# Linear attention and the entry of the experts, issued batch by batch

## The chip, the cores and the metric

The kernel runs on one core of a Trainium2 chip. The metric is the device time in microseconds of one execution. The engines named here are TensorE (PE, with its weight loads as PEld), VectorE (DVE), ScalarE (ACT), GpSimd (POOL) and SyncE (SP, which issues DMAs).

## The reference, cut to what matters

The program is a small perceiver with two batches of 128 tokens of width 128. It has six residual steps, each on a layer norm of x. Steps four to six are a cross attention over a context of 2048 rows, a linear attention, and a mixture of experts. Only the last two are touched:

```python
# linear attention: 16 heads of width 8, 64 features a head
q_prime = relu(einsum('bhtd,hdm->bhtm', q, proj))
k_prime = relu(einsum('bhtd,hdm->bhtm', k, proj))
context = einsum('bhtm,bhtmd->bhtd', q_prime, cumsum(k_prime * v))
norm    = einsum('bhtm,bhtm->bht', q_prime, cumsum(k_prime))
x = x + (context / (norm + 1e-6)) @ Wout.T + bout
# experts: 32 experts of width 64, the best 8 of each token, and one shared expert
aff   = sigmoid(LN(x) @ Wr + br)
top_w = top8(aff) / sum(top8(aff))
x = x + shared(LN(x)) + sum_e w[e] * (silu(LN(x) @ Wg[e] + bg) * (LN(x) @ Wu[e] + bu)) @ Wd[e] + ...
```

## The kernel before, in words

Each engine runs an instruction list written out by hand, and semaphores order them. PSUM has eight banks of 512 columns, and every bank has a fixed use at each time. Both batches lie side by side in most tiles: `xnT` is [128, 2, 128], and `xf` is its flat view of 256 columns.

The linear attention works through masked scores: instead of cumulative sums, for each head the product k' q' of [tokens x tokens] is formed, its future part is removed, and it is multiplied with ones (the norm) and with the values. In order on TensorE:

1. `norm_T(3, ...)` transposes the normalised rows of each batch, and ScalarE copies them to `xnT`. Projections to q and k (L1411) follow for both batches at once, 256 columns each, and the values (L1413).
2. `features(p)` (L1421) for eight pairs of heads: 32 rows of q and k against a block of `pbd`, 512 columns (q and k of both batches), one PSUM bank each. ScalarE evicts pairs 0 to 3 (L714) and VectorE pairs 4 to 7 (L994).
3. `forbid_future` (L1425) writes minus a huge number over the future half of a score bank, for the half that ScalarE evicts with Relu. `pairs(b, ph)` (L1432) adds eight score multiplies on 64 rows. VectorE's half is multiplied by `causal` (L999), ScalarE's goes through Relu (L718).
4. `attend_heads` (L1246): 16 multiplies into 32-column strips of one bank, once with ones and once with the masked values `vm`, which GpSimd builds (L484). ScalarE adds 1e-6 (L722), VectorE takes the reciprocal (L1003) and multiplies (L1007).
5. `residual(5, b)` (L1260) puts x plus bias in PSUM, the output projection (L1467) adds to it.
6. Layer norm 5: statistics on VectorE (L762, L763), the power on GpSimd (L438), the scaling on VectorE (L774), the transposes on TensorE (L1075), the copies on ScalarE (L552).
7. Router logits (L1484) start from the bias rows (L1475); sigmoid (L730), top 8 and the weights on VectorE, their transpose (L1516), ScalarE's copy (L743). SyncE stores the weights to `wscr` and loads them back broadcast over 64 partitions into `big`, in three pieces (`W_LOADS`), of which the last serves experts' chunks 7 to 16.
8. `gate_up(n)` (L1496, L1497) for chunk n of two experts, silu (L738), `gated` (L1032), the product with the broadcast weights `weighed` (L1040), `down(n)` (L1506). `gate_up` runs up to 11 chunks ahead of `down`.

`keep_clock` (L1098) is a multiply whose result is not used; it keeps TensorE active while it would wait. In steps 2 to 5 both batches advance together.

Of the kernel before, what the change touches and what calls it, by code (L numbers as in the profile page):

```python
# [12 lines left out]
B = 2  # L13
T = 128
# [39 lines left out]
XNT_BANKS = [(6, 7), (0, 7), (0, 7), (4, 7), (2, 1)]  # L54
X_BANKS = {2: (2, 3), 3: (2, 3), 4: (2, 3), 5: (3, 7)}
# [6 lines left out]
def perceiver(nc, a, out):  # L62
    with ExitStack() as ctx:
# [121 lines left out]
        def pair_bank(b, u, ph):  # L185
            return 4 * b + 2 * u + ph

        def pair_rows(b, u, ph):
            slot = 4 * (2 * u + ph)
            return pTv[:, b, slot:slot + 4, :]  # L190

# [96 lines left out]
        e_k_ready = sem("e_k_ready")  # L288
# [259 lines left out]
        def _(act):  # L548
            def xnT_copy(k):
# [153 lines left out]
            for u in range(UNITS):  # L703
# [4 lines left out]
            xnT_copy(3)  # L708
            act.wait_ge(e_qk_psum_ready, 1)
            nc.scalar.activation(qk1[:, 0, :], PS[:, 0, 0:B * T], ACT.Identity,  # L710
                                 bias=vcol[:, V_Q1:V_Q1 + 1]).then_inc(e_q_ready, 1)
            for p in (0, 2, 1, 3):
                act.wait_ge(e_feat_psum_ready, 4 * (p % 2) + 4)
                nc.scalar.activation(feat[:, p, :, :].rearrange("p q t -> p (q t)"), PS[:, p, :], ACT.Relu).then_inc(e_feat_act_ready, 1)  # L714
            for ph in range(2):
                for b in range(B):
                    act.wait_ge(e_pair_psum_ready, 4 * ph + 2 * b + 2)
                    nc.scalar.activation(pair_rows(b, 0, ph), PS[:, pair_bank(b, 0, ph), :].rearrange("p (h t) -> p h t", h=4),  # L718
                                         ACT.Relu).then_inc(e_masked_act_ready, 1)
            for b in range(B):  # L720
                act.wait_ge(e_norm_ready, b + 1)
                nc.scalar.activation(qt[b][:, 0:T], PS[:, 4 * b + 1, 0:T], ACT.Identity,  # L722
                                     bias=norm_eps[:, 0:1]).then_inc(e_norm_safe, 1)

# [5 lines left out]
            nc.scalar.activation(aff[:, :, :], PS[:, 6, 0:B * E].rearrange("p (b e) -> p b e", b=B), ACT.Sigmoid).then_inc(f_affinity_ready, 1)  # L730
# [20 lines left out]
        def _(dve):  # L751
# [235 lines left out]
            dve.wait_ge(e_qk_psum_ready, 2)  # L987
            v.tensor_scalar(qk1[:, 1, :], PS[:, 1, 0:B * T], vcol[:, V_Q1 + 1:V_Q1 + 2], None, ALU.add).then_inc(e_k_ready, 1)
            dve.wait_ge(e_v_psum_ready, 1)
            v.tensor_tensor(v0[:, :, :], PS[:, 5, 0:B * D].rearrange("p (b d) -> p b d", b=B),  # L990
                            rowb[:, RB_V1:RB_V1 + 1, :].broadcast_to([T, B, D]), ALU.add).then_inc(e_v_ready, 1)
            for p in (4, 6, 5, 7):
                dve.wait_ge(e_feat_psum_ready, 4 * (p % 2) + 4)
                v.tensor_scalar(feat[:, p, :, :].rearrange("p q t -> p (q t)"), PS[:, p, :], 0.0, None,  # L994
                                ALU.max).then_inc(e_feat_dve_ready, 1)
            for ph in range(2):
                for b in range(B):
                    dve.wait_ge(e_pair_psum_ready, 4 * ph + 2 * b + 2)
                    v.tensor_tensor(pair_rows(b, 1, ph), PS[:, pair_bank(b, 1, ph), :].rearrange("p (h t) -> p h t", h=4),  # L999
                                    causal[:, None, :].broadcast_to([128, 4, T]), ALU.mult).then_inc(e_masked_dve_ready, 1)  # L1000
            for b in range(B):
                dve.wait_ge(e_norm_safe, b + 1)
# [555 lines left out]
```

## Time and profile before

| | us |
|---|---|
| median of 3 runs | 215.18 (215.16 to 215.62) |
| the profiled execution | 215.5 |
| its span, first to last instruction | 213.7 |
| TensorE busy | 206.2 (96%) |
| VectorE busy | 164.5 (77%) |
| ScalarE busy | 152.1 (71%) |
| GpSimd busy | 112.3 (53%) |
| mean granted TensorE clock | 1.000 |

Times in the rows are microseconds from the start of the span. The linear attention runs from about 167 to 183.5, layer norm, router and the experts from there to the end. A busy share near 100% tells that an engine always had an instruction in it, not that its instructions were packed as tightly as they could be; the distance between the starts of successive groups tells that.

### The profile page before, as it was taken

Reading aid. Unit: us, or ns where it says so; the run is one execution under the profiler, and the core shown is the slowest. Engines: PE = TensorE matmul, PEld = TensorE weight load, DVE = VectorE, ACT = ScalarE, POOL = GpSimd, SP = SyncE. Lnnn points to the kernel's source line nnn. Section 1 sums busy time; section 2 is a strip of 40 time slices with the busy share of each in tenths; the row PEclk is TensorE's granted clock in tenths of the full one; section 3 lists DMA queues with packets and bytes.
Section 4 is the critical chain, followed back from the end, with each engine's and each line's share of the span. In section 5 each row is a group of like instructions: output and inputs, shape, how many; then the busy total and the mean of one; then the engine's idle time right before and its main releaser. Section 6 shows DMA issues by size and latency. Waiting matters only on the chain.

```text
span 213.7 us, 5201 instructions
## 1 busy us (share of the span) xinstructions
PE 206.2 (96%) x1680; PEld 141.6 (66%) x1680; DVE 164.5 (77%) x378; ACT 152.1 (71%) x683; POOL 112.3 (53%) x168
## 2 busy tenths in 40 slices
PE   7999999999899899999999999999999999999995
PEld 6568973674896465566556556655666668778984
DVE  3385858569379989999999999999996476654754
ACT  2356166529689999999999999999997155375320
POOL 4770036300567689889897768787776160100000
PEclk9999999999999999999999999999999999999999
DMA  5945009955910354598799532421000000006910
GB/s 118 364 115 124 7 1 255 206 136 159 288 48 20 87 130 102 126 207 160 179 163 252 135 100 78 117 67 41 2 2 3 0 3 0 3 6 174 192 29 25
DMA packets 38488, 22.58 MB, mean 106 GB/s; under 512 B 4889, under 2 KB 37310, under 8 KB 38334
## 3 DMA queue, kind: packets, MB, share of 16 engines
q1 hardware_dynamic: 38318, 22.20, 42.7%
q8 instruction: 13, 0.21, 0.5%
q14 instruction: 13, 0.11, 0.2%
q10 hardware_dynamic: 144, 0.07, 0.1%
HBM read 17.63 MB, written 4.36 MB: 103 GB/s over the span
## 4 chain that ended last, share of the span: by engine, by line
PE 61%; ACT 20%; DMA 8%; issue 5%; DVE 2%; SPq 2%; POOL 1%; ACTq 0%; DVEq 0%
ACT arena L698 13%; PE PS L1341 10%; PE PS L1362 8%; PE PS L1348 7%; DMA big<-wscr 5%; ACT arena L689 4%; PE PS L1246 4%; PE PS L1146 3%; PE PS L1111 3%; PE PS L1089 3%; PE PS L1078 3%; PE PS L1506 2%; DMA cx<-in_ctx_dram 2%; PE PS L1432 2%; PE PS L1194 2%
## 5 line engine op out<-in xcount | busy, mean ns | idle before, releaser
L935 DVE TENSOR_REDUCE mD<-PS 128x4 fp32r<-128x512 f32 x128 | 82.8, 672 | 3.8 <-PE PS L1341 2.3
L698 ACT ACTIVATE arena<-PS 128x128 f32<-128x128 f32 x256 | 78.3, 461 | 0.0
L698 ACT ACTIVATION_READ_ACCUMULATOR arena<-PS 128x1 f32 x256 | 73.8, 394 | 0.0
L1341 PE MATMUL PS<-qst,kst 128*128 128x512 f32 x128 | 54.9, 433 | 1.2 <-ACT arena L698 1.0
L689 ACT ACTIVATE arena<-PS 128x512 f32<-128x512 f32 x64 | 49.0, 766 | 0.4 <-PE PS L1348 0.4
L529 POOL TENSOR_TENSOR half<-arena 128x512 f32<-128x512 f32 x31 | 39.8, 1283 | 13.7 <-ACT arena L689 13.4
L1348 PE MATMUL PS<-mD,minus_r 128*128 128x512 f32 x128 | 43.9, 382 | 0.3 <-DVE mD L935 0.3
L1341 PEld LDWEIGHTS PS<-qst,kst 128*128 128x128 f32 x128 | 23.8, 187 | 22.7 <-issue 8.9
L1362 PE MATMUL PS<-arena,vs 128*32 128x256 f32 x512 | 34.1, 385 | 0.1
L1348 PEld LDWEIGHTS PS<-mD,minus_r 128*128 128x128 f32 x128 | 24.0, 188 | 4.7 <-DVE mD L935 1.8
L438 POOL TENSOR_TENSOR rstd<-mv,mhalf 128x1 f32<-128x1 f32 x12 | 6.5, 552 | 34.9 <-DVE mv L763 34.8
L536 POOL TENSOR_TENSOR quart<-half 128x256 f32<-128x256 f32 x31 | 22.6, 730 | 0.1
L1362 PEld LDWEIGHTS PS<-arena,vs 128*32 128x32 f32 x512 | 13.4, 109 | 14.0 <-issue 7.5
L522 POOL TENSOR_TENSOR vs<-big,rz 128x128 f32<-128x128 f32 x32 | 13.1, 408 | 5.2 <-DVE rz L951 3.1
L738 ACT ACTIVATE arena<-PS,vcol 128x256 f32<-128x256 f32 (+1 forms) x17 | 8.1, 474 | 8.4 <-PE PS L1497 8.3
L501 POOL TENSOR_TENSOR big<-big,rowb 128x512 f32<-128x512 f32 x8 | 10.2, 1281 | 7.0 <-ACT big L570 7.0
L940 DVE TENSOR_REDUCE z<-quart 128x8 f32<-128x256 f32 x31 | 12.7, 410 | 0.3 <-POOL quart L536 0.3
L1032 DVE SCALAR_TENSOR_TENSOR arena<-PS,vcol,arena 128x256 f32<-128x256 f32 (+1 forms) x17 | 8.2, 483 | 5.2 <-ACT arena L738 5.2
L484 POOL TENSOR_TENSOR vm<-v,onesm 128x128 f32<-128x128 f32 x16 | 6.7, 457 | 6.5 <-DVE v L990 3.3
L1496 PE MATMUL PS<-xnT,cxT 128*128 128x256 f32 x32 | 9.7, 386 | 0.0
L1497 PE MATMUL PS<-xnT,cxT 128*128 128x256 f32 x32 | 9.5, 379 | 0.0
L1506 PE MATMUL PS<-wd,arena 128*128 128x128 f32 x64 | 8.9, 281 | 0.1
(216 smaller groups left out, 328.5 us busy)
## 6 DMA issues: line engine op xcount, KB each, us to landing
kst<-kscr SPq DMA_DIRECT2D x64, 128.0 KB, 3.0
kscr<-khi SPq DMA_DIRECT2D x8, 256.0 KB, 3.4
kscr<-arena SPq DMA_DIRECT2D x8, 256.0 KB, 3.6
big<-wscr SPq DMA_DIRECT2D x2, 640.0 KB, 9.5
cx<-in_ctx_dram SPq DMA_DIRECT2D x4, 256.0 KB, 4.6
cx<-in_ctx_dram SPq DMA_DIRECT2D x1, 1024.0 KB, 7.1
big<-wscr SPq DMA_DIRECT2D x2, 256.0 KB, 4.4
wxq<-in_L_xattn_Wq_dram SPq DMA_DIRECT2D x4, 64.0 KB, 4.0
```

Of the source, the lines that this page charges most:

```text
L501: nc.gpsimd.tensor_tensor(rows, rows, rowb[:, RB_XV:RB_XV + 1, :].broadcast_to([128, 4, D]), ALU.add).then_inc(v_biased_ready, 1)
L522: nc.gpsimd.tensor_tensor(vs[:, t % TSLOTS, :, :].rearrange("p g (h d) -> p (g h) d", h=GH), vx[:, t // NT, t % NT, :].rearrange("p (h d) ...
L529: nc.gpsimd.tensor_tensor(half[:, t % 2, :, :, :], ex[:, t % TSLOTS, 0:G:2, :, 0:T // 2], ex[:, t % TSLOTS, 0:G:2, :, T // 2:T], ALU.add). ...
L536: nc.gpsimd.tensor_tensor(quart[:, t % TSLOTS, :, :, :], half[:, t % 2, :, :, 0:T // 4], half[:, t % 2, :, :, T // 4:T // 2], ALU.add).the ...
L689: nc.scalar.activation(ex[:, t % TSLOTS, k % G, :, :].rearrange("p h t -> p (h t)"), PS[:, k % SBANKS, :], ACT.Exp, scale=SCALE).then_inc( ...
L698: last = nc.scalar.activation(ex[:, t % TSLOTS, k % G, h, :], PS[:, k % SBANKS, T * h:T * h + T], ACT.Exp, scale=SCALE, accum_out=z[:, t % ...
L935: v.tensor_reduce(mD[:, k % MSLOTS, :], PS[:, k % SBANKS, :].rearrange("p (h t) -> p h t", h=GH), AX.X, ALU.max).then_inc(d_max_ready, 1)
L940: v.tensor_reduce(z[:, t % TSLOTS, 0:G:2, :], quart[:, t % TSLOTS, :, :, :], AX.X, ALU.add).then_inc(d_sums_ready, 1)
L1341: mm(PS[:, k % SBANKS, :], kst[:, t // 2 % KPAIRS, G * (t % 2) + g, :], qst[:, t // NT, g, :, :].rearrange("p h t -> p (h t)"), start=True ...
L1348: mm(PS[:, k % SBANKS, :], minus_r[:, :], mD[:, k % MSLOTS, :, None].broadcast_to([128, GH, T]), start=False, stop=True, skip_group_check= ...
L1362: last = mm(PS[32 * g:32 * g + 32, heads_bank(t // NT, part), 2 * T * part:2 * T * part + 2 * T], vs[:, t % TSLOTS, g, :], ex[:, t % TSLOT ...
L1506: last = mm(PS[:, 6 + b, 0:D], hidden[:, n, T * b:T * b + T] if n else hidden[0:I + E, 0, T * b:T * b + T], wd[:, n - 1, :] if n else wds[ ...
```

## The change

Batch 0 and batch 1 no longer advance together through steps 1 to 6. The sizes computed are the same; multiplies over both batches are split in two halves of 128 columns (projections) or 256 columns (features). Specifically:

- `e_project(b)`, `features(b, j)`, `forbid_future(b, ph)` and `pairs(b, ph)` are issued per batch; features of batch 0 stand on both sides of the transpose of batch 1. The banks are assigned per batch (`E_BANKS`, `E_NORM_BANK`, `E_OUT_BANK`), and one features bank holds q and k of two pairs of one batch.
- ScalarE makes batch 0's q and k, ScalarE and VectorE batch 1's q and k; VectorE copies batch 1's `xnT`.
- The value projection moves behind all features. The heads of batch 0 are applied between score groups of batch 1; the norm multiplies of batch 1 are issued in two halves around `project_out(0)`.
- The router's bias rows and a `keep_clock` stand ahead of `project_out(1)`. The router is issued per batch, and gate and up of chunks 0 to 2 are issued for batch 0's columns around batch 1's transpose, and for batch 1's columns behind its router multiply. Before, two chunks stood ahead of the weights' transpose, now three.
- Of the `keep_clock` multiplies two of 512 columns and two of 128 are gone, and one of 128 columns is added ahead of `project_out(1)`.

The core of it on TensorE:

```diff
             norm_T(3, (0,))
-            keep_clock(wT[:, 0:4, :].rearrange("p n o -> p (n o)"), 1)
-            keep_clock(wT[:, 0, :], 3)
-            norm_T(3, (1,))
-            pe.wait_ge(xnT_ready, 8)
-            for i in range(2):
-                mm(PS[:, i, 0:B * T], wT[:, 4 + i, :], xf, start=True, stop=True).then_inc(e_qk_psum_ready, 1)
...
-            for ph in range(2):
-                pe.wait_ge(e_feat_act_ready, 2 * ph + 1)
-                forbid_future(0, 0, ph)
-                pe.wait_ge(e_feat_dve_ready, 2 * ph + 1)
-                forbid_future(1, 0, ph)
-                pe.wait_ge(e_feat_act_ready, 2 * ph + 2)
-                pe.wait_ge(e_feat_dve_ready, 2 * ph + 2)
-                for b in range(B):
-                    pairs(b, ph)
+            keep_clock(wT[:, 0, :], 2)
+
+            def e_project(b, banks):
+                for i in range(2):
+                    mm(PS[:, banks[i], 0:T], wT[:, 4 + i, :], xnT[:, b, :], start=True, stop=True).then_inc(e_qk_psum_ready, 1)
+
+            def features(b, j):
+                for n in range(4):
+                    p = 2 * n + j
+                    rows = slice(32 * n, 32 * n + 32)
+                    mm(PS[:, E_BANKS[b][n], 2 * T * j:2 * T * j + 2 * T], pbd[rows, 2 * p:2 * p + 2, :].rearrange("p h m -> p (h m)"),
+                       qk1[rows, :, T * b:T * b + T], start=True, stop=True).then_inc(e_feat_psum_ready, 1)
...
+            pe.wait_ge(xnT_ready, 7)
+            e_project(0, (0, 1))
...
+            features(0, 0)
+            norm_T(3, (1,))
+            features(0, 1)
+            pe.wait_ge(xnT_dve_ready, 1)
+            pe.wait_ge(x_bias_ready, 8)
+            e_project(1, (1, 3))
+            forbid_future(0, 0)
+            pe.wait_ge(e_q_ready, 2)
+            pe.wait_ge(e_k_dve_ready, 1)
+            features(1, 0)
+            features(1, 1)
+            pe.wait_ge(e_feat_dve_ready, 2)
+            for b in range(B):
+                last = mm(PS[:, 0, D * b:D * b + D], xnT[:, b, :], wT[:, 6, :], start=True, stop=True)
+            last.then_inc(e_v_psum_ready, 1)
+            pairs(0, 0)
             pe.wait_ge(e_v_ready, 1)
+            forbid_future(0, 1)
+            pairs(0, 1)
...
+            forbid_future(1, 0)
+            pairs(1, 0)
+            pe.wait_ge(e_masked_act_ready, 2)
+            pe.wait_ge(e_masked_dve_ready, 2)
+            attend_heads(0, E_NORM_BANK[0], head_ones, pair_slot, e_norm_ready)
+            forbid_future(1, 1)
+            pairs(1, 1)
+            pe.wait_ge(e_vmasked_ready, 1)
+            attend_heads(0, E_OUT_BANK[0], head_values, pair_slot, e_out_ready)
+            residual(5, 0)
+            pe.wait_ge(e_masked_act_ready, 4)
+            pe.wait_ge(e_masked_dve_ready, 4)
+            attend_heads(1, E_NORM_BANK[1], head_ones, pair_slot, e_norm_ready, (0, 1))
+            project_out(0)
+            attend_heads(1, E_NORM_BANK[1], head_ones, pair_slot, e_norm_ready, (2, 3))
+            residual(5, 1)
+            attend_heads(1, E_OUT_BANK[1], head_values, pair_slot, e_out_ready)
...
+            keep_clock(wT[:, 0, :], 1, bank=4)
+            project_out(1)
             norm_T(4, (0,))
-            keep_clock(wT[:, 0, :], 1)
-            norm_T(4, (1,))
-            keep_clock(wT[:, 0, :], 2)
-            pe.wait_ge(xnT_ready, 10)
+            keep_clock(wT[:, 0, :], 2, bank=0)
...
+            route(0)
+            first, second = slice(0, T), slice(T, 2 * T)
+            gate(0, first)
+            up(0, first)
+            gate(1, first)
+            norm_T(4, (1,))
+            up(1, first)
+            gate(2, first)
+            up(2, first)
+            route(1)
+            for n in range(3):
+                gate(n, second)
+                up(n, second)
```

## Rows read from the trace of the kernel before

**Rows 1.** Busy time by engine in one stretch, with granted clock (PEclk), DMA share, GB/s.

```profile
core 0: us, PE busy (x) PEld busy (x) DVE busy (x) ACT busy (x) POOL busy (x), PEclk, DMA share, GB/s
171.50:183.50 12.00, 11.96 (x220) 9.50 (x221) 7.97 (x13) 6.68 (x12) 3.35 (x8) 1.00 0.01 3
```

**Rows 2.** The chain that ended last: start, length, what.

```profile
189.69 0.37 ACT arena L743
...
194.88 10.62 DMA big<-wscr
...
205.59 0.44 DVE arena L1040
```

**Rows 3.** The waits after 190, and TensorE's last row in the timeline.

```profile
DVE arena L1040 <- DMA big<-wscr: 3.0, 1, 3.0
...
205.32 5.99 PE L1506 MATMUL PS<-wd,arena 128*128 128x128 f32 x44
```

**Rows 4.** Timeline of TensorE in the linear attention; xN counts passes.

```profile
169.75 1.13 PE L1411 MATMUL PS<-xnT,wT 128*128 128x256 f32 x4 [0.35 <-ACT xnT L552]
...
171.50 2.00 PE L1421 MATMUL PS<-qk,pbd 32*128 32x512 f32 x16 [0.18 <-issue]
173.43 0.74 PE L1425 MATMUL PS<-future_r,minus_r 128*128 128x512 f32 x2
174.19 2.06 PE L1432 MATMUL PS<-big 64*128 64x128 f32 x32
176.18 0.74 PE L1425 MATMUL PS<-future_r,minus_r 128*128 128x512 f32 x2
...
182.57 0.71 PE L1260 MATMUL PS<-xb,ident 128*128 128x128 f32 x4
183.12 0.61 PE L1467 MATMUL PS<-wT,aT 128*128 128x128 f32 x4
183.56 1.02 PE L1098 MATMUL PS<-wT,ident 128*128 128x512 f32 x2
184.52 0.63 PE L1475 MATMUL PS<-brb,causal 1*128 1x32 f32 x4
```

**Rows 5.** Timeline of TensorE in the first self attention, two short windows.

```profile
35.55 0.50 PE L1083 MATMUL PS<-khi,minus_r 128*128 128x512 f32 x1
35.98 0.70 PE L1189 MATMUL PS<-big,q0T 32*128 32x512 f32 x2
...
43.90 0.49 PE L1260 MATMUL PS<-xb,ident 128*128 128x128 f32 x2
44.31 1.08 PE L1246 MATMUL PS<-arena,onesm 128*32 128x128 f32 x32
45.21 1.06 PE L1246 MATMUL PS<-arena,vm 128*32 128x128 f32 x32
46.20 0.49 PE L1260 MATMUL PS<-xb,ident 128*128 128x128 f32 x2
```

**Rows 6.** Timelines of ScalarE, VectorE and GpSimd around the linear attention and layer norm.

```profile
167.51 0.27 ACT L552 COPY xnT<-PS 128x128 f32<-128x128 f32 x1 [3.41 <-PE PS L1075]
...
171.86 3.35 POOL L484 TENSOR_TENSOR vm<-v,onesm 128x128 f32<-128x128 f32 x8 [3.30 <-DVE v L990]
...
172.76 2.48 DVE L994 TENSOR_SCALAR big<-PS 128x512 f32<-128x512 f32 x4 [0.97 <-PE PS L1421]
...
180.06 0.37 ACT L722 ACTIVATE qt<-PS,norm_eps 128x128 f32<-128x128 f32 x1 [0.49 <-PE PS L1246]
...
180.45 1.85 DVE L1003 RECIPROCAL qt<-qt 128x128 f32<-128x128 f32 x2 [0.79 <-ACT qt L722]
...
183.54 0.30 DVE L762 BATCH_NORM_STATS2 st<-PS 128x6 f32<-128x128 f32 x1 [0.55 <-PE PS L1467]
...
185.56 0.27 ACT L552 COPY xnT<-PS 128x128 f32<-128x128 f32 x1 [2.73 <-PE PS L1075]
186.08 0.27 ACT L552 COPY xnT<-PS 128x128 f32<-128x128 f32 x1 [0.25 <-PE PS L1075]
187.06 0.22 ACT L730 ACTIVATE aff<-PS 128x64 f32<-128x64 f32 x1 [0.72 <-PE PS L1484]
```

More of the change, by code:

```diff
@@ L548, in _, with xnT_copy @@
         def _(act):
-            def xnT_copy(k):
-                for b in range(B):
+            def xnT_copy(k, batches=range(B)):
+                for b in batches:
                     act.wait_ge(xnT_psum_ready, B * k + b + 1)
@@ L715, in _, with e_query @@
-            for ph in range(2):
[L716 to L720, printed above, removed]
+            xnT_copy(3, (0,))
+            def e_query(b):
+                act.wait_ge(e_qk_psum_ready, 2 * b + 1)
+                nc.scalar.activation(qk1[:, 0, T * b:T * b + T], PS[:, b, 0:T], ACT.Identity,
+                                     bias=vcol[:, V_Q1:V_Q1 + 1]).then_inc(e_q_ready, 1)
@@ L726, in _ @@
+            e_features(0, 0)
+            e_query(1)
+            e_features(0, 2)
+            e_features(1, 0)
+            e_features(1, 2)
+            e_masked(0, 0)
+            e_masked(0, 1)
+            e_masked(1, 0)
+            e_safe_norm(0)
+            e_masked(1, 1)
+            e_safe_norm(1)
             act.wait_ge(vcol_ready, 1)
@@ L1001, in _ @@
[L1001 to L1014 removed]
+            e_features(1, 3)
@@ L1239, in _, with attend_heads @@
             b_shift(1)
-            def attend_heads(b, bank, weights, slot, done):
-                for c in range(GH):
+            def attend_heads(b, bank, weights, slot, done, columns=range(GH)):
+                for c in columns:
                     for g in range(G):
@@ L1247, in attend_heads @@
                                   start=(c == 0), stop=(c == GH - 1), skip_group_check=True)
-                last.then_inc(done, 1)
+                if columns[-1] == GH - 1:
+                    last.then_inc(done, 1)
             def head_ones(b, h):
@@ L1480, in _, with route @@
-            pe.wait_ge(xnT_ready, 10)
+            keep_clock(wT[:, 0, :], 2, bank=0)
             pe.wait_ge(ld["moe2"], 16 * 5)
             pe.wait_ge(ld["moe"], 16 * 3)
-            for b in range(B):
-                last = mm(PS[:, 6, E * b:E * b + E], xnT[:, b, :], wr[:, :], start=False, stop=True, skip_group_check=True)
-            last.then_inc(f_logits_ready, 1)
+            def route(b):
+                pe.wait_ge(xnT_ready, 8 + b)
+                last = mm(PS[:, 5, E * b:E * b + E], xnT[:, b, :], wr[:, :], start=False, stop=True, skip_group_check=True)
+                if b == B - 1:
+                    last.then_inc(f_logits_ready, 1)
@@ new lines, in gate, with up @@
+            def gate(n, columns):
+                rows = 128 if n else I
+                weights = wg[:, 2 * n - 2:2 * n, :].rearrange("p e i -> p (e i)") if n else wgs[:, :]
+                mm(PS[0:rows, n % FBANKS, columns], weights, xf[:, columns], start=True, stop=True)
+            def up(n, columns):
+                rows = 128 if n else I
+                weights = wu[:, 2 * n - 2:2 * n, :].rearrange("p e i -> p (e i)") if n else wus[:, :]
+                last = mm(PS[0:rows, n % FBANKS, B * T + columns.start:B * T + columns.stop], weights, xf[:, columns],
+                          start=True, stop=True)
+                if columns.stop == B * T:
+                    last.then_inc(f_gate_up_ready, 1)
@@ L1510, in down @@
                         last.then_inc(f_sum_ready, 1)
-            for n in range(2):
-                gate_up(n)
             pe.wait_ge(f_weights_ready, 1)
@@ L1517, in _ @@
             last.then_inc(f_weightsT_psum_ready, 1)
-            for n in range(2, 7):
+            for n in range(3, 7):
                 gate_up(n)
```

155 lines of the change are left out of this document (79 added, 76 removed).

## The prediction

> **What bounds the kernel now.** The time is 215.18 us by the median of three runs; the profiled execution took 215.5, of which 213.7 is the span. All sums below are shifts inside that span, and I add them to 215.18.
>
> I read the chain of waits backwards first, since the change sits in the last fifth of the run. The end is set by a broadcast of the routing weights, not by the experts' matmuls: ScalarE copies the transposed weights at 189.69, they go to DRAM and come back on every partition, the last piece lands at 205.5, and VectorE's first product with it starts at 205.59 [rows 2]. VectorE had stood idle 3.0 us for that landing [rows 3]. TensorE was only just ahead: of the 44 passes in its last row four, from 205.32, need no late piece, so it was free at 205.32 + 0.44 = 205.76 and the first product was there at about 206.0 [rows 3]. So whatever moves the copy at 189.69 moves the end one for one, and expert work done earlier is worth nothing while the broadcast is later.
>
> Next I asked what sets 189.69. From 171.50 to 183.50 TensorE is busy 11.96 of 12.00 us at a granted clock of 1.00 [rows 1]. Its own order of work is the bound there; the dependent steps (layer norm, copies, router) follow once each. So the question is how long TensorE's list is after the change, and when it may start.
>
> The third reading is the price of each block, as the distance from its first start to the next block's. A matrix multiply in this precision is two passes (the forbid_future one is a single pass). Eight pairs of features cost 173.43 - 171.50 = 1.93; sixteen score multiplies on 64 rows 176.18 - 174.19 = 1.99 [rows 4]. Two multiplies on the whole array right after column-tiled heads cost 183.12 - 182.57 = 0.55, the next two of the same shape 183.56 - 183.12 = 0.44 [rows 4]: 0.11 more only because the first follows another shape. Where one residual multiply stands alone between head groups it costs 44.31 - 43.90 = 0.41 instead of 0.22, a head group 45.21 - 44.31 = 0.90 when another follows and 46.20 - 45.21 = 0.99 when the whole array follows [rows 5]. One 512-column pass of forbid_future's kind alone between 32-row multiplies costs 35.98 - 35.55 = 0.43 [rows 5], where two together cost 174.19 - 173.43 = 0.76 [rows 4]. So each change of tile shape costs about 0.1 going out, and another 0.1 on the first pass when it goes to the whole array or to 64 rows. None of these places waits for data.
>
> **The change part by part: until batch 1's features.** Removed: one 512-column and one 128-column keep_clock. Batch 0's normalised rows are copied at 167.51 for 0.27 [rows 6], so e_project(0) starts at 167.83. A consumer starts 0.42 after a two-pass multiply (183.12 to 183.54) [rows 4, 6]; the query activation and then the key activation, both on ScalarE now, take 0.37 each [rows 6], overlapping a little, to 168.94. features(0, 0) starts 169.04, takes 0.52 with the shape's first pass, plus 0.1 to leave it. Only then comes norm_T(3, (1,)), at 169.66. The copy of batch 1 is thus there at 170.25, where before the projections of both could start at 169.75 [rows 4]: batch 1 enters some 0.5 us later. The transpose between two shapes is about 0.25 (the 0.43 above, for a quarter of the columns), features(0, 1) 0.6, so e_project(1) starts at 170.55 and its key is in PSUM at 171.30. (VectorE's copy of xnT, 169.97 to 170.25, is covered by features(0, 1).) VectorE meanwhile reads batch 0's features from 170.66 for 0.69 (a quarter of its 2.48, less overlap) [rows 6], adds batch 1's key bias until 171.67, and features(1, 0) starts at 171.77. forbid_future(0, 0) is hidden in that wait. Before, the features of both batches started at 171.50 [rows 4]. So the overlap has bought exactly batch 0's features and one forbid_future.
>
> **From there TensorE has no gap**, so its list is summed:
> - features of batch 1: a pass of 128 columns takes 0.11 (0.44 for four), so one of 512 takes 0.43, and the eight, four abreast, 4 x 0.43 = 1.72 of their 1.93; half of the 1.72 and all of the rest: 1.07
> - the value projection, now behind the features and between two shapes: 0.55 + 0.09 = 0.64 (before it ran ahead of 171.50)
> - four score groups of eight: 1.99 less eight at 0.11: 1.09 each, 4.36
> - three forbid_future, each alone: 0.43 each, 1.29
> - norm of batch 0, values of batch 0, values of batch 1: 0.99 each, 2.97
> - norm of batch 1 in two halves: 0.55 each, 1.10
> - residual(5, 0), project_out(0), residual(5, 1), each alone: 0.42 each, 1.26
> - the router's bias rows and a keep_clock, now ahead of project_out(1): four passes 0.47 (from [rows 4], where they filled idle time) and two 0.22: 0.69
>
> Sum 13.38, so project_out(1) starts at 185.1, against 183.12 + 0.22 = 183.34 before: 1.8 later. Taking the passes one by one gives 185.04; I keep 185.1. VectorE and ScalarE do not bind behind it: the masked scores of batch 1 are ready at 180.9 against 181.4 needed; batch 1's reciprocal (0.95, half of 1.85) [rows 6] ends at 184.4; its heads wait for TensorE and end at 184.8, which itself hides all but 0.2 to 0.3 of the 0.69. GpSimd's eight masks take 3.35 [rows 6] and end at about 177.4, before 180.0 when they are needed. If that cover were gone, every us would be a us of path.
>
> **The tail gives a little back.** Batch 1's norm no longer queues behind batch 0's. Uncontended it is 0.42 to the statistics (183.54), 2.02 from there to the copy (185.56), 0.27 for the copy [rows 6]: the copy starts 185.1 + 0.42 + 2.02 = 187.54, against 186.08 [rows 6]: 1.46 later. Then six half-batch expert passes stand ahead of route(1), to 188.0, about 0.2 past the copy, but the router has two passes fewer (0.22) and a gap ahead of it is gone: the affinities start at about 188.4 against 187.06 [rows 6], 1.3 to 1.4 later. The top-8 chain, the transposed weights and the store are unchanged, except that TensorE stands ready when the weights come (0.06 won). Copy of the weights: +1.3. The three experts started early spare 0.86 after it, but TensorE would be through at 205.76 + 1.3 - 0.86 = 206.2 with the first late product at 206.0 + 1.3 = 207.3: they are worth nothing. No DMA is moved, added or grown; the broadcast is the same 15.8 us from copy to landing [rows 2].
>
> Forecast: 215.18 + 1.3 = 216.5 us.
>
> **Bounds and the drain.** The unknown is whether the switches cost here what they cost in [rows 4, 5]. The list has 17 changes of shape against 6 in the same stretch before. The 11 extra at 0.1 are 1.1, and seven more first passes (five on the whole array, two on 64 rows) at 0.1 are 0.7. If none of them cost, the shift is 1.3 - 1.8 = -0.5. Upward: if each extra switch waited for the last pass to finish (0.27: the four passes at 182.57 last 0.71 and the last starts 0.55 - 0.11 = 0.44 in, instead of the 0.20 seen), 11 x 0.07 = 0.8 more. The rows sit between, with 0.99 - 0.90 = 0.09 on leaving the heads, and I take their value. The Trainium skill, page "TensorEngine Tiling (Array Packing)", section Key Properties, says that changing the tiling mode drains the engine; the trace agrees in kind, with about 0.09 of the 0.16 that a whole drain would take. By the rule in full the time would be 217.3; by the rows 216.5.
>
> **Rivals.**
> - *The switches are hidden* (faster). All operands are long ready in the new order, so weights might load under the previous shape. For it: [rows 4, 5] hold few cases. Against: in those no data was awaited either. With all 1.8 hidden: 215.18 - 0.5 = 214.7. It turns the sign once more than 1.3 of 1.8 is hidden. Chance 0.10 for a result beyond the no-change band, 0.04 for one inside.
> - *A full drain at each switch*: 217.3, chance 0.08.
> - *The experts' matmuls set the end*, should the broadcast take 1 us less than it did: then TensorE's 206.2 against 206.0 gives 215.4, no measurable change. Against: 3.0 us idle for the DMA [rows 3]. Chance 0.05.
> - *The clock drops*: TensorE now stands idle about 0.7 us near 168.4 and near 189.6, and the 512-column keep_clocks are gone. The granted clock was 1.00 [rows 1], and shorter gaps (0.35 before 169.75 [rows 4]) did not lower it. A pass at 1.2 GHz streams in twice its 0.11, so if 1.5 us of the list ran there it would be 218.0. Chance 0.04.
>
> **How the numbers follow.** The main case has 0.69, its own range 215.8 to 217.1 (0.3 either way on the start of the list, 0.4 on its length). Its low tail inside the band has 0.03. About 0.2% (0.43 us) is what a measurement of this kernel can tell from no change: 214.75 to 215.61. Faster 0.11, same 0.11, slower 0.78. The range that leaves out 0.2 is 214.9 to 217.3, from nearly all switches hidden to the full drain.
>
> **What would show it.** Right: project_out(1) near 185.1, the weights' copy near 191.0, VectorE still idle for the broadcast and longer than 3.0 us, forbid_future alone at about 0.43, TensorE without gaps from 171.8 to 184.8. Wrong: forbid_future followed by its pairs within 0.25 us, features(1, 0) well ahead of 171.5, or VectorE not waiting for the last landing.

## The result, and the profile after

| | before | after |
|---|---|---|
| median (range, executions) | 215.18 us (214.34 to 215.62, 6) | 218.57 us (217.72 to 219.67, 6) |
| ratio, 95% interval | | 1.0157 [1.0122, 1.0192] |
| profiled execution / its span | 215.5 / 213.7 | 218.59 / 216.9 |
| mean granted clock | 1.000 | 1.000 |

The kernel is slower, as forecast, but by 3.4 us and not by 1.3: the time lies above my range. Executions more than 1.5% above the fastest of the same kernel are left out of the medians and ranges below, and the profiled executions of 1, 3 and 10 are themselves among those left out. "Span" is the time from the first to the last instruction; every execution has one on record.

One of the six executions of the changed kernel, the longest (219.67 us), has a mean granted clock of 0.992; the others have 0.999 or 1.000. The median does not rest on it.

Times of one place in the program are, as before, microseconds from the start of the span of the profiled execution. The chain that ended last, of the changed kernel (start, length, what), shows where the forecast was short:

```profile
191.13 0.37 ACT arena L774
191.52 3.03 DMA wscr<-arena
197.90 10.69 DMA big<-wscr
```

ScalarE's copy of the transposed weights, which I had put near 191.0, starts at 191.13 (chain of waits), against 189.69 [rows 2]: 1.44 later. Then comes a length that I had not looked at: from the issue of the store to the end of it 3.03 us. In the kernel before it was issued at 190.08 and the first load behind it on SyncE's queue at 191.56, 1.48 later. SyncE's queue of the changed kernel (the six loads are issued some 0.65 apart in both kernels):

```profile
191.52 0.31 SPq L419 DMA_DIRECT2D wscr<-arena  x1
194.57 3.97 SPq L423 DMA_DIRECT2D big<-wscr  x6
```

This makes it 3.05 in the changed kernel. The last load takes 10.69 from issue to landing, as before (10.62) [rows 2]. 1.44 + 1.57 + 0.07 is 3.1 of the 3.2 us by which the span grew.

TensorE's timeline of the changed kernel, from the entry of batch 0 to the weights' transpose:

```profile
166.87 0.27 PE L1121 MATMUL PS<-ident,xn 128*128 128x128 f32 x1
...
168.74 0.71 PE L1463 MATMUL PS<-qk,pbd 32*128 32x256 f32 x8 [0.54 <-ACT qk L723]
169.39 0.33 PE L1121 MATMUL PS<-ident,xn 128*128 128x128 f32 x1
...
171.16 0.51 PE L1468 MATMUL PS<-future_r,minus_r 128*128 128x512 f32 x1 [0.15 <-ACT big L728]
171.60 1.15 PE L1463 MATMUL PS<-qk,pbd 32*128 32x256 f32 x16
172.68 0.71 PE L1502 MATMUL PS<-wT,xnT 128*128 128x128 f32 x4
173.32 1.16 PE L1477 MATMUL PS<-big 64*128 64x128 f32 x16
174.41 0.50 PE L1468 MATMUL PS<-future_r,minus_r 128*128 128x512 f32 x1
174.84 1.16 PE L1477 MATMUL PS<-big 64*128 64x128 f32 x16
...
181.41 0.64 PE L1292 MATMUL PS<-arena,onesm 128*32 128x128 f32 x16
181.98 0.49 PE L1514 MATMUL PS<-wT,aT 128*128 128x128 f32 x2
...
184.40 0.63 PE L1538 MATMUL PS<-brb,causal 1*128 1x32 f32 x4
...
185.28 0.39 PE L1514 MATMUL PS<-wT,aT 128*128 128x128 f32 x2
...
190.47 0.62 PE L1602 MATMUL PS<-ident,wfull 128*32 128x128 f32 x4 [0.28 <-DVE wfull L1072]
```

From 171.60 to 185.28 no row has idle time ahead of it. The prices, read start to start as in [rows 4], are features 172.68 - 171.60 = 1.08, values 0.64, a score group 1.09, one forbid_future between score groups 174.84 - 174.41 = 0.43, half a head group 0.57. Busy time of the engines there:

```profile
core 0: us, PE busy (x) PEld busy (x) DVE busy (x) ACT busy (x) POOL busy (x), PEclk, DMA share, GB/s
171.60:184.40 12.80, 12.80 (x222) 9.79 (x221) 7.47 (x13) 5.36 (x10) 3.90 (x9) 1.00 0.01 3
```

The waits after 189 us of the changed kernel on the late pieces (total, times, longest):

```profile
DVE arena L1086 <- DMA big<-wscr: 6.2, 2, 4.9
...
PE PS L1594 <- DVE arena L1086: 2.7, 1, 2.7
```

VectorE waits 4.9 us at the first late piece where it waited 3.0 [rows 3], and TensorE, which was 0.3 us short of waiting before, now stands idle for 2.7, so the half columns of the experts issued early bought nothing.

**What held the store.** DMA traffic of the changed kernel in two windows, 192.20 to 193.45 and 193.45 to 194.50 (packets, MB, share of the 16 engines):

```profile
q1 hardware_dynamic: 45, 0.03, 10.1%
q8 instruction: 1, 0.02, 6.3%
...
q1 hardware_dynamic: 3, 0.00, 1.6%
```

q1 is the store: 48 packets. 45 go while one record of the queue called "instruction" (13 of them in the run, 0.21 MB, so 16 KB each) occupies one of the 16 DMA engines from 192.24 to 193.50; the last three go only when it has ended. In the kernel before, that record came at 203.55, amid the broadcast, and the window of the store, 190.8 to 191.5, holds the store alone:

```profile
q1 hardware_dynamic: 48, 0.03, 18.7%
```

So the theory, formed from the trace: the changed program's instruction load meets a transfer on which everything waits, and makes it 1.6 us longer. The packets account for the larger part: the last of the 48 ends 2.21 us after the store's issue instead of 1.10. The other 0.46 lies between the last packet and SyncE's next issue, 0.84 instead of 0.38, and no packet fills it.

### The profile page after: what moved, and what is told of

Its sections match the earlier page's. It is cut to its first block, busy times and chain, and to the rows that moved or that the text cites. A ratio compares the mean times of both kernels' runs of the same rounds, so it can differ in the third digit from the quotient of the medians.

```text
span 216.9 us, 5262 instructions
## 1 busy us (share of the span) xinstructions
PE 207.1 (96%) x1706; PEld 143.6 (66%) x1706; DVE 164.4 (76%) x379; ACT 151.8 (70%) x684; POOL 112.2 (52%) x168
## 4 chain that ended last, share of the span: by engine, by line
PE 81%; ACT 6%; DMA 6%; DVE 2%; SPq 1%; issue 1%; POOL 0%; DVEq 0%; ACTq 0%
PE PS L1388 15%; PE PS L1409 15%; PE PS L1395 12%; DMA big<-wscr 5%; PE PS L1292 4%; PE PS L1192 3%; PE PS L1157 3%; PE PS L1144 3%; PE PS L1135 3%; PE PS L1124 3%; ACT arena L709 2%; PE PS L1594 2%; PE PS L1477 2%; PE PS L1240 2%; PE PS L1152 2%; PE PS L1185 2%
## 5 line engine op out<-in xcount | busy, mean ns | idle before, releaser
L700 ACT ACTIVATE arena<-PS 128x512 f32<-128x512 f32 x64 | 48.5, 758 | 0.4 <-PE PS L1395 0.4
L1594 PEld LDWEIGHTS PS<-wd,arena 128*128 128x128 f32 x64 | 8.3, 191 | 3.5 <-DVE arena L1086 2.8
L1086 DVE TENSOR_TENSOR arena<-arena,big 128x256 f32<-128x256 f32 x16 | 5.9, 417 | 6.2 <-DMA big<-wscr 6.2
```

Of the source, the lines that this page charges most:

```text
L700: nc.scalar.activation(ex[:, t % TSLOTS, k % G, :, :].rearrange("p h t -> p (h t)"), PS[:, k % SBANKS, :], ACT.Exp, scale=SCALE).then_inc( ...
L1594: last = mm(PS[:, 6 + b, 0:D], hidden[:, n, T * b:T * b + T] if n else hidden[0:I + E, 0, T * b:T * b + T], wd[:, n - 1, :] if n else wds[ ...
```

## The experiments

All ratios are against the kernel before, run on the same chip, with a 95% interval. "Entry" is TensorE's transposition of batch 0 ahead of the linear attention: 167.20 before, 166.87 after. From it to the weights' copy it is 22.48 us before and 24.27 after, +1.79: the part that I had forecast as 1.3. The experiments first ask whether the instruction load is what holds the store, by adding small matmuls whose results nobody reads; those are extra work and change nothing of the output. Where a code cut shows words in place of code, it is a summary of the edit.

**1. The changed kernel with 48 more instructions at the start.**

```
-            keep_clock(arena[:, 128:256], 10, arena[:, 0:128])
+            keep_clock(arena[:, 128:256], 8, arena[:, 0:128])
+            keep_clock(arena[:, 128:160], 14, arena[:, 0:128])
```

> The changed kernel with 12 more small multiplies (48 more TensorE instructions) in the idle first 5 us, nothing else. Theory: a 16 KB load of TensorE's instructions, made every 256 instructions or so, starts at 192.24 in the changed kernel and holds one DMA engine for 1.27 us just as the 32 KB store of the routing weights wants it; that is why the store takes 3.03 instead of 1.47 us. With 48 more instructions ahead the load comes at about 188 and the store takes 1.5 again: time 218.6 - 1.5 = 217.1. Rival: the store is slower for another reason (state of the queue, the later time); then it stays at 3.0 and the time at 218.6.

Measured 219.56 us (218.42 to 221.44, three of six executions), 1.0233 [1.0178, 1.0288]. The added matmuls delayed the first real one from 6.74 to 12.39 us, so the total says nothing of the theory. What lies behind the entry does: entry to copy 24.27 as in the changed kernel, store 1.48 instead of 3.05, no instruction load on it (the nearest ended 1.2 us ahead of the store's issue), and entry to end 47.66 against 49.99. Of these 2.33 us 1.57 are the store; the other 0.76 is the broadcast behind it, 10.02 from the last issue to the first late product instead of 10.78.

**2. The kernel before with 120 more instructions,** to put the load onto its store.

```
-            keep_clock(arena[:, 128:256], 10, arena[:, 0:128])
+            keep_clock(arena[:, 128:256], 2, arena[:, 0:128])
+            keep_clock(arena[:, 128:144], 38, arena[:, 0:128])
```

> The kernel before with 120 more TensorE instructions in the first 5 us (2 wide and 38 narrow warm-up multiplies in place of 10 wide ones). Theory: the instruction load that came at 203.6 moves forward to about 190 to 192; if it starts between 189.9 and 190.9 it holds a packet of the store and the store takes up to 3 us instead of 1.47: time 215.2 + 1.3 = 216.5. If it falls outside that window the time is 215.2. Rival: no link between instruction load and store: the store stays at 1.5 wherever the load falls.

229.45 us, 1.068 [1.0649, 1.071]: the start was delayed to 20.07 us, and the load started 2.7 us ahead of the store, which took 1.49. No test of the theory, except that a load that misses the store leaves it alone.

**3. The attention's new order alone:** the experts' entry as before, and the 48 instructions of 1 at the start.

```
-            route(0) ... gate/up by halves, norm_T(4, (1,)) amid them
+            norm_T(4), both batches' logits, gate_up(0), gate_up(1)
```

> The changed kernel's attention with the entry of the experts as before (both batches' router together behind both transposes, bias rows behind project_out(1), no half gates), and the 48 extra instructions. Theory (TensorE's list is longer): from batch 0's transpose at the attention's entry to ScalarE's copy of the routing weights was 22.5 us before and 24.3 in the changed kernel; here 23.9 to 24.1, so the attention carries nearly all of it; time 216.7 with a store of 1.5. Rival (the loss sits in the entry, where half gates stand ahead of the router): near 22.5 here and 215.2.

221.34 us (219.36 to 221.64, three of four executions), 1.0278 [1.0229, 1.0327], with the same delayed start (first transposition at 12.39). Entry to copy 24.25: the attention's part alone carries the whole +1.8. An instruction load ended at 199.93, 0.8 us after the store's issue, and the store took 1.88.

**4. The experts' entry alone:** the kernel before with route(0), half gates, norm_T(4, (1,)) amid them.

```
+            route(0)
+            gate(0, first); up(0, first); gate(1, first)
+            norm_T(4, (1,))
+            up(1, first); gate(2, first); up(2, first)
+            route(1), then the second halves
```

> The kernel before with only the experts' entry of the change: router per batch, chunks 0 to 2 in halves. Batch 1's rows follow batch 0's by only 0.5 us here, and its transpose stands behind route(0) and three half gates that wait for batch 0's copy: the stretch from the attention's entry to the copy of the routing weights grows from 22.5 to about 23.4, time 216.0. Rival (the halves fill idle time only): 22.3 to 22.5 and 215.2 or a little less. The load of instructions may fall elsewhere than before; the store's own time is read apart.

215.91 us (215.51 to 216.78), 1.0045 [1.0016, 1.0073]. Entry to copy 23.67, +1.2, since batch 1's transposition, which could have followed at once, waits behind the halves (187.57 instead of 185.71, with an entry only 0.38 later). With 3 this is not additive: in the changed kernel batch 1 comes 1.9 us behind batch 0 anyway, and the halves fill that.

**5. As 1, with matmuls of 8 rows and 8 columns,** to spare the start (seven wide and 15 tiny ones in place of ten wide).

> The changed kernel again with 48 more TensorE instructions in the first 5 us, now 15 very small multiplies (8 columns by 8) in place of three wide ones, so that the start is not delayed (the first try held back the first transpose from 6.7 to 12.4 us, but its store took 1.48 us with the instruction load 2.2 us ahead of it). Theory (the instruction load held the store): first transpose near 6.7, store 1.5, time 218.6 - 1.5 = 217.1, ratio to the kernel before 1.009. Rival (store slow for another reason): 218.6, ratio 1.016.

218.4 us (216.71 to 219.55), 1.0156 [1.0113, 1.0198], the same as the changed kernel. Behind the entry: copy after 24.27, store 1.47. But in this execution the start lost 2.8 us (entry 169.65), which hides the gain. The edit does not always cost that: 7 and 8 have the same start and reach the entry at 167.18 and 167.25. The profiled execution is the longest of the six, and the median span is 216.15 against 216.85 in the changed kernel. The total missed what I expected; in the profile the store did not.

**6. The kernel before with 84 more instructions** (seven wide and 24 tiny), to hold its store.

> The kernel before with 84 more TensorE instructions at the start, the same small ones. With 120 the load of instructions came 20.2 us after the attention's entry and 2.7 us ahead of the store; with none 36 us after it. Theory: with 84 it comes near 23 us after the entry, on the store, which then takes 2 to 3 us instead of 1.49, and the time is 215.9 to 216.7. If it misses by a microsecond, 215.2 and a store of 1.5. Rival: store 1.5 though a load lies on it.

This one hit. The chain of it:

```profile
190.08 2.33 DMA wscr<-arena
195.74 10.65 DMA big<-wscr
```

and its DMA traffic from 190.3 to 191.3:

```profile
q1 hardware_dynamic: 46, 0.03, 12.4%
q8 instruction: 1, 0.02, 5.5%
```

With nothing else changed between the entry and the store (entry to copy 22.48) the store takes 2.34 us instead of 1.48, and the span is 214.6, 0.9 more: here the lateness goes through to the end one for one. Over ten executions the median is 215.05 (214.24 to 216.89), 1.0019 [0.9987, 1.005], and the profiled execution is one of the long ones (216.37). So the timed executions as a whole don't show the loss: six of the ten spans lie at 212.5 to 213.4 and four at 214.4 to 215.2, and whether the load was on the store in those four only, no profile tells.

**7. Grouping the masks' matmuls** in the changed kernel with the start of 5: forbid_future(0, 1) right behind the value projection, forbid_future(1, 1) right behind (1, 0).

```
+            forbid_future(0, 1)
             pairs(0, 0)
-            forbid_future(0, 1)
```

> The changed kernel (with the 48 instructions of the run before it) with two forbid_future passes moved next to passes of the same shape: (0,1) behind the value projection, (1,1) behind (1,0). Same work, three changes of tile shape fewer. Theory (each change costs 0.1 going out and 0.1 on arrival): from the attention's entry to the copy of the weights 24.3 - 0.4 = 23.9, time 0.4 below that of the run with the 48 instructions. Rival (changes of shape are free, or VectorE sets the pace): no difference.

216.84 us (215.35 to 218.13, three of four executions), with a ratio on record of 1.0138 [1.009, 1.0187]; so few executions so far apart say nothing of the total. Entry to copy is 23.69, 0.58 less than in 5: each change of tile shape has its price.

**8. All of the attention regrouped** behind the new entry: norm_T(3, (1,)) ahead of features(0, 0), both score halves of a batch together, both norms, both values, residuals, projections; experts' entry with norm_T(4) for both ahead of route(0) and half gates.

```
-            features(0, 0); norm_T(3, (1,)); features(0, 1)
+            norm_T(3, (1,)); features(0, 0); features(0, 1)
...
+            norms of both batches, values of both, residuals, projections
```

> The early overlap kept, the rest regrouped: batch 1's transpose ahead of batch 0's features, both forbid_future of a batch together, then all score groups, norms of both batches, values of both, both residuals, both projections (as before the change), bias rows behind them, router per batch ahead of the half gates. Theory: TensorE's list from batch 1's features to the second projection is 11.1 instead of 13.7 us, and the stretch from the attention's entry to the copy of the weights 21.7 (before 22.5, changed 24.3); time 215.2 - 0.8 = 214.4 if the store is not hit. Rival (what costs is the split by batch itself, twice as many waits): 22.5 or more and no faster than before.

216.16 us (214.63 to 217.15), 1.0051 [1.0025, 1.0077]. The second output projection starts 15.66 us after the entry where it was 16.14 before: batch 0's early features do buy 0.5 us once the switches are taken back. But the copy came 23.03 after the entry, not 21.7. Among the waits from 184 to 191:

```profile
ACT arena L774 <- PE PS L1602: 1.2, 1, 1.2
```

The weights were ready at 188.46 and transposed only at 189.62, because the third early expert stood ahead of the transposition on TensorE. This is a loss that the prediction had not named: early expert work worth nothing can still cost.

**9. As 5, but with the twelve tiny matmuls (48 instructions) where TensorE waits anyway,** behind e_project(0), not at the start.

```
             e_project(0, (0, 1))
+            for _ in range(12):
+                mm(PS[0:8, 5, 0:8], wT[:, 0, 0:8], wT[:, 0, 8:16], start=True, stop=True)
```

> The changed kernel with 48 more TensorE instructions, now in the 0.7 us in which TensorE waits for batch 0's q and k: 12 multiplies of 8 by 8 columns, 0.03 us a pass, so that neither the start of the kernel nor the list is touched. Theory (the instruction load held the store): the copy of the weights at 191.1 as in the changed kernel, the load ahead of it, the store 1.5 instead of 3.0, time 218.6 - 1.5 = 217.1, ratio 1.009. Rival (store slow for another reason): 218.6 and 1.016.

217.84 us (216.56 to 218.49), 1.0117 [1.007, 1.0164]. Its chain, and its DMA traffic from 189.8 to 190.9, where the load now is, ahead of the store:

```profile
191.46 0.37 ACT arena L774
191.85 1.46 DMA wscr<-arena
196.66 10.20 DMA big<-wscr
```

```profile
q8 instruction: 1, 0.02, 5.4%
```

Store back to 1.47; span 215.1 against 216.9. Of the 1.72 us the store gives 1.57 and a shorter broadcast (10.20 instead of 10.69) 0.49; the copy came 0.33 later. The profiled execution took 217.67, 2.57 more than its span: the longer program has one instruction load more, at 216.96, behind the last instruction. That does not explain the median, since only one other execution has such a surplus (2.99) and four have 1.7 to 1.8. By the spans, which leave it out, the median is 215.65 (214.8 to 216.6) against 216.85 (216.0 to 217.9) in the changed kernel: 1.2 less, where the theory asked for 1.57. The ranges overlap, and so do the intervals of the ratios, so it is the profile that carries the verdict on the store.

**10. Eight tiny matmuls (32 instructions) in that place.** If the load's moment were a plain count of instructions it would move by two thirds as much as in 9.

> The changed kernel with 8 small multiplies (32 instructions) in TensorE's early wait instead of 12. With 12 the store was back at 1.47 us, but the larger program needed a fourteenth load of instructions, 1.8 us after the span's end, and the time around the span grew from 1.7 to 2.6 us. With 8 there should be 13 loads, the last one ahead of the store and clear of it. Theory: store 1.5, time around the span 1.7, median 218.6 - 1.5 = 217.1 or a little less. Rival (the held store belongs to the one profiled execution and not to the timed ones): median 218.6 as for the changed kernel.

217.73 us (217.36 to 219.89, four of six executions), 1.0138 [1.0077, 1.0199]. In the profiled execution (221.31) the load did not move: it started 25.3 us after the entry, 25.4 in the changed kernel, 22.8 in 9. The expectation of a free store missed, and the store was held again:

```profile
191.90 0.37 ACT arena L774
192.29 3.18 DMA wscr<-arena
198.80 11.22 DMA big<-wscr
210.60 6.32 PE PS L1596 x38
```

So the profiled executions of 9 and 10, the same edit in two sizes, have the load on either side of the store, and the store follows it. The timed executions do not tell the two apart: 217.84 against 217.73, and median spans 215.65 against 215.95. What fixes the load's moment stays open.

**11. Regrouped, with two experts started early instead of three,** and the twelve tiny matmuls of 9.

```
-            three experts' halves ahead of the weights' transposition
+            two
```

> The regrouped kernel with two experts' chunks in halves ahead of the weights' transpose instead of three, and the 48 instructions in TensorE's early wait instead of at the start. In the regrouped kernel the second projection came 0.5 us earlier than before the change, counted from the attention's entry, and the affinities too, but TensorE was still busy with the third chunk when the weights were ready and transposed them 1.2 us late. Theory: the stretch from entry to copy is 21.9 (before 22.5, changed 24.3, regrouped 23.0); time 215.0 - 0.6 = 214.4 with an unhit store. Rival (the weights' transpose is not held by the third chunk): 23.0 again.

215.0 us (213.84 to 216.43), 0.9999 [0.997, 1.0029]. Entry to copy 22.15, now 0.3 less than before. The transposition on TensorE was at 188.28, its wait gone; a load ending at 190.14 stretched the store to 1.85.

**12. As 11, with the broadcast issued from two queues:** SyncE issues the even experts' three pieces, ScalarE the odd ones' three.

```
-                for u in range(2):
-                    sp.dma_start(w_rows[I * u:I * u + I, first:end, :], ...[u, first:end, :]...)
+                sp.dma_start(w_rows[0:I, first:end, :], ...[0, first:end, :]...)
...
+                if n == 2:
+                    act.wait_ge(f_weights_stored, 16)
+                    for m, (first, end) in enumerate(W_LOADS):
+                        act.dma_start(w_rows[I:2 * I, first:end, :], ...[1, first:end, :]...)
```

> The run before with ScalarE's queue issuing the three broadcast pieces of the odd experts (behind its silu of chunk 2) beside SyncE's three. In all kernels the six issues take 0.65 us each, one after the other, so the last starts 3.3 us after the first. Theory: the last issue comes 1.5 to 2 us earlier, VectorE's wait for the last piece shrinks from about 3 to about 1 us, then TensorE's own work sets the end, some 0.3 to 1 us gained: 213.8. Rival (the 2 MB themselves are the bound): the last piece lands when it did and nothing is gained.

214.23 us (213.78 to 214.69), 0.9954 [0.9926, 0.9982]: faster than both kernels. Entry to copy is 22.16; VectorE waits 2.1 for the broadcast; the store is still held (2.08).

**13. The two queues alone, in the kernel before.**

> The kernel before the change with the same two queues. Prediction's claim on test: behind the broadcast TensorE has only 0.3 us of slack, so that a broadcast landing 1.5 us earlier gives no more than about 0.3 us: 214.7, and the first late product starts when TensorE is through, near 205.8. Rival: the time falls by the full 1.5 us, TensorE's list was not close behind.

214.37 us (214.04 to 214.65), 0.9952 [0.9928, 0.9976]. This is as much as 12 gained (0.9954): the regrouped attention adds nothing to the two queues that can be measured, though its store was the longer one (2.08 against 1.49). The last issue goes from 194.88 to 193.11 and VectorE's first late product from 205.59 to 203.63, 1.96 earlier; the end of the span moves 0.96. There the bound changes hands, as TensorE's last row and the longest waits in this kernel's tail show:

```profile
205.27 5.08 PE L1511 MATMUL PS<-wd,arena 128*128 128x128 f32 x44
```

```profile
DVE x L1070 <- PE PS L1511: 2.0, 1, 2.0
DVE arena L1045 <- DMA big<-wscr: 1.1, 1, 1.1
```

44 passes run without a hole, and VectorE waits for TensorE at the end, not the other way round. Both my sizes missed: 0.3 by the slack that the first late product has, and 1.5. The slack was 0.96: 0.3 at the first product and some 0.1 more at each later piece, because VectorE handed over a piece every 0.53 us where TensorE needs 0.44.

**14. As 12, without the twelve tiny matmuls.**

> The regrouped kernel with two early chunks and two queues, without any extra instructions. With 48 extra the load started 0.2 us ahead of the store and the store took 2.08 us. Without them it should start some 2 us later, behind the store. Theory: store 1.5, median 214.2 - 0.5 = 213.7, ratio 0.993. Rival: the load, now amid the broadcast, holds one of its pieces as long as it held the store: 214.2 or more.

214.62 us (214.06 to 215.38), 0.9982 [0.9955, 1.0008]. The load comes at 191.92, behind the store, which takes 1.47; but there it falls on the broadcast, where SyncE's last issue comes 1.4 us after the one before instead of 0.65, and ScalarE's last one too. Nothing was gained on 12.

**The stores of all profiled executions** side by side. "Load" is the instruction load nearest to the store; "last packet" is the end of the store's last packet, counted from its issue; "store" is from its issue to the next issue of SyncE.

| | load | store issued | last packet | store | next issue, after the load's end |
|---|---|---|---|---|---|
| before | 203.55 | 190.08 | 1.10 | 1.48 | |
| after | 192.24 to 193.50 | 191.52 | 2.21 | 3.05 | 1.07 |
| 10 | 192.93 to 194.44 | 192.29 | 2.38 | 3.20 | 1.05 |
| 6 | 190.35 to 191.23 | 190.08 | 1.38 | 2.34 | 1.19 |
| 12 | 189.97 to 191.07 | 190.18 | 1.12 | 2.08 | 1.19 |
| 3 | 198.97 to 199.93 | 199.09 | 1.11 | 1.88 | 1.04 |
| 11 | 189.17 to 190.14 | 189.33 | 1.13 | 1.85 | 1.05 |
| 1, 2, 5, 7, 8, 9 | ended 0.9 to 1.5 ahead of the store's issue | | 1.10 to 1.11 | 1.47 to 1.49 | |
| 4, 13, 14 | over 0.7 behind the next issue | | 1.10 to 1.11 | 1.47 to 1.49 | |

Six executions have a load in the way, and in each SyncE goes on 1.04 to 1.19 us after that load has ended; nowhere else is the store longer than 1.49. But the six are not alike. In the changed kernel, 10 and 6 the store's last three packets start only when the load has ended. In 12, 3 and 11 the load ends about when the store's first packet starts, all 48 packets are on time, and SyncE still goes on late. From the last packet to the next issue it is 0.72 to 0.96 us in all six and 0.36 to 0.38 in all others. What delays the completion there, the traces do not show.

## Why the prediction was right and wrong

- **The bound.** Right: TensorE's list sets the copy, the broadcast sets the end. The clock stayed at 1.00 in the profiled execution, VectorE waits longer than 3.0, TensorE has no gap from 171.6 to 185.28. One timed execution in six has 0.992. No profile shows where its clock fell; in that of 10, whose mean is 0.992 too, it fell behind the broadcast and not in the list, where my rival had put it.
- **Batch 1's features.** 4.73 us after the entry; forecast 171.77 - 167.20 = 4.57. Right within 0.16.
- **The list.** 13.68 against 13.38. The prices held: forbid_future alone 0.43 (0.43), score groups 1.09 (1.09), features 1.08 (1.07), values 0.64 (0.64), single projections 0.42 (0.42), head groups 1.01 (0.99), halves 0.57 (0.55). Of the 0.30 that the sum fell short, 0.19 is the bias rows with their keep_clock (185.28 - 184.40 = 0.88 against 0.69). The drain in full and the hidden switches, two of the rivals, are both out: 7 confirms the prices from the other side. It has three changes of shape and three first passes fewer, which by the forecast's prices is 0.6, and got 0.58 back.
- **From project_out(1) to the copy.** 5.85 against 5.9. Sum: the copy +1.79 from the entry instead of +1.3, and 191.13 against my 191.0 in absolute time, as the entry of this execution came 0.33 sooner.
- **"No DMA is moved, added or grown; the broadcast is the same 15.8 us from copy to landing."** This is the step that failed. From copy to the first late product it was 208.68 - 191.13 = 17.55 where it had been 15.90. The store in it is 3.05 instead of 1.48, and 1.57 us is the whole rest of the miss. I had counted the kernel's own transfers. The instruction load is another tenant of the same 16 engines, and the one that came at 203.55 in the kernel before came at 192.24 here. None of my rivals had that mechanism, so my range ended too low. Shown, in the profiled executions: that the store is long when the load meets it (the table; 6, where nothing else changed between the entry and the store; 9 against 10), and that its last three packets start only at the load's end in the changed kernel, 10 and 6. Not shown: what delays the completion behind the last packet, 0.46 of the 1.57. Argued only: that the timed executions met the load like the profiled one. The median span of 9 is 1.2 below the changed kernel's, which fits; but 10's is 0.9 below it too, though its profiled store was held, and 6 shows no loss.
- **Early experts worth nothing.** Right, with 2.7 us of idle TensorE behind them. They can be worse than nothing, as 8 and 11 showed.
- **The slack at the end.** I gave TensorE's own end as 0.3 us short of binding and made a rival of it at 1 us less broadcast, with 215.4. 13 shows that the end follows the broadcast for 0.96 us. That rival was mis-sized, which touched no term of the sum.
- **The chances.** Added up from the rivals they give 0.10 for faster and 0.12 for no change, not 0.11 and 0.11. It changes nothing else.

The Trainium skill, page "Runtime: NRT & Kernel Launch", section "🔬 Instruction fetch mechanics", says that an engine's instructions are refilled in blocks of 16 KiB over a DMA queue that its sequencer drives, and that crossing a block is mostly hidden. By that rule the trace agrees on the size (13 records, 0.21 MB), and TensorE itself waited nowhere in the list, though two of the loads fall into it (at 175.91 and 182.13). What was not hidden is the effect on another queue's store: 1.48 to 3.05 us.

## What to carry to other kernels

When one small DMA stands on the path, look at which instruction loads fall near it, before and after, and read issue to next issue of that transfer separately from the broadcast behind it; forecast its length as a pair of values, free and held, not as a constant. Compare spans as well as times: a load behind the last instruction lengthens the one and not the other. On TensorE, count changes of tile shape as list items of their own: splitting the batches made the copy 1.8 us later here. With the switches taken back, the earlier start was worth 0.5 at the second projection and nothing that the total shows. And stop filling a wait with early work one item before the instruction that the path waits for.

## What the runs showed of the hardware

- A 16 KB instruction load takes 0.9 to 1.8 us, by its DMA share on one of the 16 engines. When it met a 48-packet store, SyncE's next issue came 1.04 to 1.19 us after the load's end, and 1.85 to 3.2 us after the store's issue, where a free one takes 1.48. In three of the six cases all 48 packets had been on time.
- 84 instructions more in the kernel before moved the thirteenth load from 203.55 to 190.35; in the changed kernel 48 moved it 2.6 to 3.1 us against the entry (9, 1, 5), 32 not at all. It also moves by itself: in 13, where TensorE's list is that of the kernel before, it came at 201.79.
- With one load more behind the last instruction, time minus span was 2.57 in the profiled execution of 9 and 2.75 in that of 1. In four of the six executions of each it was 1.7 to 1.8 all the same.
- In 10, TensorE stood idle 3.05 us for the broadcast, and the granted clock fell during its last passes, which took 6.32 us instead of 5.03; in the profiled execution of the changed kernel it had stood idle 2.65 us and the clock stayed at 1.00. From 212.25 to 215.60 the granted clock was 0.50, the lower of its two levels (1.2 GHz), and a pass started every 0.21 us instead of every 0.11. The windows of 10, with the mean granted clock in the third place from the end:

```profile
208.00:210.50 2.50, 0.00 (x0) 0.00 (x0) 0.38 (x2) 0.00 (x0) 0.00 (x0) 1.00 0.20 35
210.50:213.00 2.50, 2.40 (x16) 2.31 (x17) 2.50 (x9) 0.00 (x0) 0.00 (x0) 0.84 0.00 0
213.00:216.00 3.00, 3.00 (x18) 3.00 (x17) 1.74 (x6) 0.00 (x0) 0.00 (x0) 0.56 0.00 0
```

- From the last issue to the first late product the same six transfers, issued from one queue, took 9.3 to 11.3 us in different executions, with no relation to the instruction load that I could find. That spread is larger than most effects told here, and it stays open.
